# Four attention layers and two feed-forwards: the order of all stages, and the places of 25 warming products, replaced

## The diff under test

The same 864 entries stand in the list in another order. No instruction, operand, buffer or semaphore wait is added, removed or altered, and the DMA issues on their own queues keep their order. The diff below shows the start, the scores and softmax of the first quantised attention (pass 2), the gated feed-forward of batch 0, and the end; everything between is reordered in the same manner.

```diff
 SCHEDULE = """
-1clear 0clear 0ctx_turn 0stats_ctx 0aggr_ctx 0square_ctx 1restof0 0stats_x 0power_ctx 0norm_keep 0restof0 0aggr_x
-0ctx_norm 0restof0 0square_x 0norm_turn 0power_x 1restof0 0norm 0dve_take 0ctx_keep 0turn 0k 0act_take 0consts 0q0
-0k_keep0 1stats_ctx 0v 0q_keep0 1aggr_ctx 0k_keep1 1square_ctx 0q1 0v_keep 1power_ctx 1ctx_turn 1stats_x 0q_keep1
...
-0v_keep 1act_take 1dve_take 0score0 1bias 0score1 0max0 1q0 1k 1q_keep0 0clamp0 0max1 0exp0 1q1 0max2 1v 0clamp1 0max3
-1k_round 1q_widen0 0invert0 1v_round 0clamp2 1q_keep1 0exp1 1v_keep 1q_widen1 1k_part 0clamp3 0scale0 0weigh0
-1k_spread 0invert1 0exp2 0scale1 1score0 0round0 1score1 1max0 0weigh1 0flip0 1max1 0churn1of2 0exp3 0invert2 0round1
-0churn1of2 0scale2 1clamp0 0churn1of2 1max2 0weigh2 0churn1of2 0evac0 0flip1 1exp0 0invert3 0round2 0values0 0press3
-0flip2 1clamp1 0round3 1exp1 1invert0 0evac1 0flip3 1scale0 0evac2 0values1 1weigh0 0evac3 0values2 1max3 0values3 0v
-1invert1 1clamp2 1scale1 1exp2 0average 1weigh1 0out 1round0 1round1 0v_round 1invert2 1clamp3 1scale2 1exp3 1flip0
...
-0average 1score0 1score1 1max0 0out 0v 0sum 1clamp0 0stats_next 1exp0 0k 0aggr_next 1max1 0power_next 0norm 1clamp1
-0turn 0act_take 0dve_take 0bias 1max2 1exp1 0gate0 1bias 1max3 0k_keep0 1clamp2 0v_keep 1exp2 0gate1 0k_keep1 1invert0
-1invert1 1scale0 1weigh0 1invert2 0up0 1clamp3 1round0 1scale1 1weigh1 0gelu0 0up1 0gelu1 1round1 0mix0 1scale2 0mix1
-1weigh2 1flip0 0mix2 0down0 1evac0 1exp3 0mix3 1round2 0down1 1invert3 1press3 1round3 1flip1 0ff_sum 1flip2 1evac1
...
-0up0 1spin_keep1 1settle1 1out 0up1 1sum 0gelu0 1stats_next 1aggr_next 1power_next 0down0 0bias 0gelu1 1norm 1turn
-0down1 1act_take 1dve_take 1bias 1up0 0ff_sum 1up1 1gelu0 1down0 1gelu1 1down1 1ff_sum
+0stats_ctx 0ctx_turn 0aggr_ctx 0square_ctx 0stats_x 0ctx_keep 0aggr_x 0square_x 0power_ctx 0power_x 0ctx_norm
+0norm_turn 1clear 0norm 0clear 1restof0 0restof0 0norm_keep 0turn 0dve_take 0consts 1stats_ctx 0restof0 1stats_x
+1aggr_ctx 0k 1restof0 0act_take 1aggr_x 0v 1square_ctx 0k_keep0 1power_ctx 0q0 0k_keep1 0v_keep 0q1 0q_keep0 1ctx_norm
...
+0q1 0q_widen0 0v_keep 1power_next 1norm 1turn 0q_keep1 0k_part 0k_spread 1act_take 0q_widen1 1bias 1dve_take 0score0
+0score1 1q0 1k 1v 0max0 0clamp0 1q1 1q_keep0 0exp0 0max1 1k_round 0max2 1q_widen0 0max3 1v_round 0invert0 0scale0
+1k_part 1q_keep1 1k_spread 0clamp1 0weigh0 0clamp2 1v_keep 1q_widen1 0clamp3 1score0 0round0 1score1 0bias 0flip0
+0exp1 1max0 1max1 1clamp0 0invert1 0scale1 0exp2 0exp3 1clamp1 0churn1of2 0weigh1 0churn1of2 1max2 0invert2 1clamp2
+0scale2 0evac0 0round1 0values0 1exp0 0invert3 1exp1 0churn1of2 0press3 0weigh2 0churn1of2 0flip1 0round2 1exp2
+0round3 0flip2 1invert0 0flip3 0evac1 0evac2 0evac3 1invert1 0values1 0values2 0values3 1scale0 0average 1weigh0 1max3
...
+1max0 0bias 1clamp0 0sum 0stats_next 0aggr_next 0v 0power_next 0k 1max1 0norm 1clamp1 1exp0 0turn 1invert0 0k_keep0
+0act_take 0dve_take 1scale0 1max2 1clamp2 1max3 1exp1 1weigh0 1invert1 1round0 0gate0 1scale1 1exp2 0gate1 1clamp3
+0v_keep 1flip0 0bias 1invert2 0k_keep1 1weigh1 1exp3 1scale2 1weigh2 0up0 0gelu0 1round1 1flip1 1invert3 0gelu1
+1press3 1evac0 0mix0 1values0 1round2 1round3 0up1 1flip2 1evac1 0mix1 1flip3 1evac2 1evac3 1values1 0mix2 0mix3
...
+1spin1 1spin_keep1 1settle1 0up0 1out 1sum 1stats_next 1aggr_next 0gelu0 1power_next 0up1 0down0 1norm 0bias 0gelu1
+1turn 1act_take 1bias 1dve_take 0down1 1up0 1gelu0 0ff_sum 1up1 1gelu1 1down0 1down1 1ff_sum
 """.split()
```

More of the change, by code:

```diff
@@ L224 @@
 SCHEDULE = """
-1clear 0clear 0ctx_turn 0stats_ctx 0aggr_ctx 0square_ctx 1restof0 0stats_x 0power_ctx 0norm_keep 0restof0 0aggr_x
-0ctx_norm 0restof0 0square_x 0norm_turn 0power_x 1restof0 0norm 0dve_take 0ctx_keep 0turn 0k 0act_take 0consts 0q0
-0k_keep0 1stats_ctx 0v 0q_keep0 1aggr_ctx 0k_keep1 1square_ctx 0q1 0v_keep 1power_ctx 1ctx_turn 1stats_x 0q_keep1
-0mask0 1ctx_keep 1ctx_norm 0score0 0late_consts 1norm_keep 1norm_turn 0score1 0max0 1k 1aggr_x 0clamp0 1square_x 0max1
-1power_x 1mask_turn 1v 0max2 1mask_keep 0exp0 1norm 1turn 1v_keep 0clamp1 1k_keep0 1act_take 0flip0 0exp1 1dve_take
@@ L230 @@
[L230 to L244, removed]
@@ L245 @@
-1sum 0turn 1restof2 1stats_post 0act_take 0bias 1restof2 1aggr_post 0dve_take 1power_post 0k 1gain 1post 0q0 0k_round
-1stats_next 0q1 0q_keep0 0k_part 0v 1aggr_next 0q_keep1 1power_next 1norm 0v_round 0q_widen0 0k_spread 1turn 0q_widen1
-0v_keep 1act_take 1dve_take 0score0 1bias 0score1 0max0 1q0 1k 1q_keep0 0clamp0 0max1 0exp0 1q1 0max2 1v 0clamp1 0max3
-1k_round 1q_widen0 0invert0 1v_round 0clamp2 1q_keep1 0exp1 1v_keep 1q_widen1 1k_part 0clamp3 0scale0 0weigh0
-1k_spread 0invert1 0exp2 0scale1 1score0 0round0 1score1 1max0 0weigh1 0flip0 1max1 0churn1of2 0exp3 0invert2 0round1
@@ L250 @@
-0churn1of2 0scale2 1clamp0 0churn1of2 1max2 0weigh2 0churn1of2 0evac0 0flip1 1exp0 0invert3 0round2 0values0 0press3
-0flip2 1clamp1 0round3 1exp1 1invert0 0evac1 0flip3 1scale0 0evac2 0values1 1weigh0 0evac3 0values2 1max3 0values3 0v
-1invert1 1clamp2 1scale1 1exp2 0average 1weigh1 0out 1round0 1round1 0v_round 1invert2 1clamp3 1scale2 1exp3 1flip0
-1weigh2 0sum 0stats_next 0k 0aggr_next 1evac0 0power_next 0k_round 0norm 1round2 0turn 0v_keep 1flip1 0act_take
-0dve_take 0bias 0k_spread 1evac1 0q0 1invert3 0k_part 0q1 1press3 0q_keep0 0q_keep1 0q_widen0 0q_widen1 1round3
@@ L255 @@
[L255 to L259, removed]
@@ L260 @@
-0average 1score0 1score1 1max0 0out 0v 0sum 1clamp0 0stats_next 1exp0 0k 0aggr_next 1max1 0power_next 0norm 1clamp1
-0turn 0act_take 0dve_take 0bias 1max2 1exp1 0gate0 1bias 1max3 0k_keep0 1clamp2 0v_keep 1exp2 0gate1 0k_keep1 1invert0
-1invert1 1scale0 1weigh0 1invert2 0up0 1clamp3 1round0 1scale1 1weigh1 0gelu0 0up1 0gelu1 1round1 0mix0 1scale2 0mix1
-1weigh2 1flip0 0mix2 0down0 1evac0 1exp3 0mix3 1round2 0down1 1invert3 1press3 1round3 1flip1 0ff_sum 1flip2 1evac1
-1flip3 0stats_next 1values0 1evac2 1values1 0aggr_next 1evac3 1values2 0power_next 1values3 1v 0norm 1average 0turn
@@ L265 @@
[L265 to L279, removed]
@@ L280 @@
-0stats_next 1inv_denom0 0aggr_next 1first0 1total2 1spread0 1flip3 0power_next 1first1 1values0 0norm 1first2 1values1
-1total3 1first3 1spin0 0turn 1spin_keep0 1values2 1inv_denom1 0dve_take 0act_take 1spread1 1values3 1settle0 1spin1
-0up0 1spin_keep1 1settle1 1out 0up1 1sum 0gelu0 1stats_next 1aggr_next 1power_next 0down0 0bias 0gelu1 1norm 1turn
-0down1 1act_take 1dve_take 1bias 1up0 0ff_sum 1up1 1gelu0 1down0 1gelu1 1down1 1ff_sum
+0stats_ctx 0ctx_turn 0aggr_ctx 0square_ctx 0stats_x 0ctx_keep 0aggr_x 0square_x 0power_ctx 0power_x 0ctx_norm
@@ new lines @@
+0norm_turn 1clear 0norm 0clear 1restof0 0restof0 0norm_keep 0turn 0dve_take 0consts 1stats_ctx 0restof0 1stats_x
+1aggr_ctx 0k 1restof0 0act_take 1aggr_x 0v 1square_ctx 0k_keep0 1power_ctx 0q0 0k_keep1 0v_keep 0q1 0q_keep0 1ctx_norm
+1square_x 1ctx_turn 0q_keep1 1power_x 1norm_turn 0late_consts 0mask0 1norm_keep 0score0 1ctx_keep 1norm 0score1 0max0
+1mask_turn 1mask_keep 0clamp0 1turn 0exp0 0max1 0max2 1act_take 0clamp1 0clamp2 1v 1k 1dve_take 0max3 0exp1 1v_keep
+1q0 1k_keep0 0exp2 1k_keep1 0flip0 1q1 1q_keep0 0clamp3 1q_keep1 0flip1 0first0 0total0 0total1 0exp3 0denom0 0flip2
@@ new lines @@
+1mask0 0inv_denom0 0spread0 0total2 1score0 1score1 1max0 0first1 0first2 0flip3 0values0 0values1 0values2 1clamp0
+1max1 0total3 1clamp1 0denom1 0first3 1max2 1exp0 0inv_denom1 1total0 0spin0 0spin_keep0 1exp1 1flip0 0values3 1clamp2
+1first0 1max3 0spread1 0spin1 0spin_keep1 0settle0 1clamp3 1exp2 1flip1 0settle1 0v 1exp3 0out 1total1 1first1 1denom0
+1flip2 1inv_denom0 1total2 1spread0 1total3 1flip3 1values0 1denom1 0sum 1values1 1inv_denom1 0stats_post 1spread1
+0aggr_post 1first2 1spin0 0v_keep 0k 0square_post 1first3 1values2 1spin_keep0 1spin1 1spin_keep1 1values3 0k_keep0
@@ new lines @@
+1settle0 1v 0power_post 1settle1 0post 1out 0turn 0act_take 0k_keep1 1sum 0dve_take 1k 0q0 0q1 1stats_post 1aggr_post
+1square_post 0q_keep0 0mask1 1v_keep 0q_keep1 1k_keep0 1power_post 1post 0mask3 1k_keep1 0mask0 0mask2 1turn 1act_take
+1dve_take 0score0 0score1 1q0 0max0 0clamp0 0max1 1q_keep0 1q1 0clamp1 1mask1 1mask0 0max2 1q_keep1 0exp0 1mask3 0max3
+0exp1 1mask2 1score0 1score1 0bias 0flip0 0clamp2 0flip1 1max0 0clamp3 0exp2 0flip2 0exp3 0evac0 1max1 1clamp0 1clamp1
+0flip3 1exp0 0evac1 1exp1 0evac2 0values0 0values1 0evac3 1max2 0values2 1flip0 0lift0 1clamp2 0values3 0back0 0lift1
@@ new lines @@
+1max3 0back1 1clamp3 1evac0 0denom0 0denom1 1flip1 0inv_denom0 1values0 1exp2 1flip2 1exp3 0inv_denom1 0share0 0share1
+1evac1 0attend 0att_keep 1flip3 1values1 1lift0 1evac2 0out 1evac3 1back0 1values2 0sum 1denom0 0stats_post 1values3
+1lift1 0restof2 0restof2 1back1 1inv_denom0 0aggr_post 0gain 1share0 0power_post 0post 1bias 1denom1 0stats_next
+1restof2 1inv_denom1 0aggr_next 1share1 1attend 0power_next 1att_keep 0norm 0turn 0act_take 1out 0dve_take 0q0
```

(34 more changed lines are left out.)

## What the kernel has to compute

```python
x = rmsnorm(x + attn0(rmsnorm(x), rmsnorm(ctx)) @ Wo)        # L0
x = layernorm(x + attn1(x, ctx) @ Wo, g, b)                  # L1, integer mask as weights
# L2: q, k, v and the probabilities rounded to 8 bits
x = x + quantised_attn(ln1(x), ln1(x)) @ wo
x = x + quantised_attn(ln2(x), ctx) @ wo
a, g = split(ln3(x) @ ff_w1); x = x + (a * gelu(g)) @ ff_w2
# L3
x = x + attn(ln1(x), ctx) @ ow
x = x + attn(ln2(x), ln2(x), mask) @ ow
x = x + gelu(ln3(x) @ w1 + b1) @ w2
```

```python
fq = lambda x, d, zp: (clip(round(x / d) + zp, 0, 255) - zp) * d
sim  = einsum('bhid,bhjd->bhij', fq(q, dq, 128), fq(k, dk, 128)) * SCALE
attn = softmax(sim)
out  = einsum('bhij,bhjd->bhid', fq(attn, dw, 0), fq(v, dv, 128))
```

## The kernel as it stood

| what | value |
|---|---|
| time, median of 3 runs | 190.76 us (189.92 to 190.8) |
| the profiled execution's slowest core (core 5) | span 196.1 us, mean granted clock 0.889 |
| the same execution, core 0 | span 188.0 us, mean granted clock 0.964 |
| busy on the slowest core: PE, DVE, ACT, POOL | 169.6, 135.4, 117.4, 39.9 us |
| busy on core 0: PE, DVE, ACT, POOL | 160.1, 135.3, 116.9, 39.9 us |

### Its profile

The page is one execution under the profiler, slowest core; times in us unless marked ns, Lnnn a source line. Parts: engine busy times, 40 slices in busy tenths (PEclk is TensorE's granted clock), DMA queues, the critical chain, the costliest instruction groups (busy, mean ns, idle before and its releaser), DMA issues.

```text
span 196.1 us, 3784 instructions; the slowest of 8 cores (181.8 to 196.1 us)
## 1 busy us (share of the span) xinstructions
PE 169.6 (86%) x1319; PEld 127.0 (65%) x1319; DVE 135.4 (69%) x428; ACT 117.4 (60%) x394; POOL 39.9 (20%) x66
## 2 busy tenths in 40 slices
PE   2598999999878379659779989999989999999994
PEld 1285676665446236436569968898666676679893
DVE  6269998699877698897975775628377678963100
ACT  0413995289316999668469902792677248984140
POOL 7111002210132235316034211100403110022100
PEclk9999999999999976996999888888888888888888
DMA  5729663359926194000000000000000000000000
GB/s 99 206 93 290 196 187 94 142 158 298 308 114 184 48 312 136 0 0 0 3 3 3 0 0 0 3 2 0 0 3 0 0 2 3 0 3 0 0 27 27
DMA packets 7306, 14.44 MB, mean 74 GB/s; under 512 B 1016, under 2 KB 5624, under 8 KB 6904
## 3 DMA queue, kind: packets, MB, share of 16 engines
q1 hardware_dynamic: 6704, 13.85, 23.5%
q10 hardware_dynamic: 584, 0.36, 0.8%
HBM read 13.95 MB, written 0.26 MB: 72 GB/s over the span
## 4 chain that ended last, share of the span: by engine, by line
PE 66%; DVE 13%; ACT 10%; DMA 4%; issue 3%; POOL 1%; ACTq 0%; DVEq 0%
PE ps L812 13%; PE ps L631 10%; PE ps L827 9%; PE ps L795 7%; PE ps L743 6%; PE ps L728 5%; ACT prob L929 5%; PE ps L664 4%; PE ps L762 4%; DMA weights<-in_attention_weights 4%; PE ps L678 2%; ACT prob L932 2%; DVE neg_max_raw L1159 2%; DVE probT L1210 2%; PE ps L711 2%
## 5 line engine op out<-in xcount | busy, mean ns | idle before, releaser
L932 ACT ACTIVATE prob<-ps,neg_max 128x128 f32<-128x128 f32 x128 | 35.0, 410 | 2.4 <-DVE neg_max L1170 1.2
L929 ACT ACTIVATE prob<-ps,neg_max,d_score 128x128 f32<-128x128 f32 x64 | 28.4, 480 | 6.0 <-DVE neg_max L1168 5.8
L1159 DVE TENSOR_REDUCE neg_max_raw<-ps 128x4 f32<-128x512 f32 x40 | 26.3, 681 | 3.0 <-PE ps L728 2.9
L812 PE MATMUL ps<-hT,w 128*128 128x128 f32 x192 | 25.8, 301 | 0.6 <-ACT hT L905 0.6
L812 PEld LDWEIGHTS ps<-hT,w 128*128 128x128 f32 x192 | 25.3, 216 | 1.4 <-issue 1.3
L1334 POOL TENSOR_TENSOR rstd<-moments,power 128x1 f32<-128x1 f32 x14 | 7.8, 558 | 65.2 <-DVE moments L1067 65.2
L631 PE MATMUL ps<-hT,weights 128*128 128x128 f32 x128 | 19.1, 298 | 1.9 <-DVE hT L1142 1.3
L743 PE MATMUL ps<-ident,prob 128*128 128x128 f32 x128 | 20.3, 296 | 0.4 <-ACT prob L932 0.4
L631 PEld LDWEIGHTS ps<-hT,weights 128*128 128x128 f32 x128 | 17.3, 207 | 4.6 <-issue 4.1
L743 PEld LDWEIGHTS ps<-ident,prob 128*128 128x128 f32 x128 | 15.3, 148 | 4.6 <-ACT prob L932 2.1
L827 PE MATMUL ps<-w,prob 128*128 128x256 f32 x64 | 17.8, 438 | 0.0
(11 more groups left out here) (134 smaller groups left out, 279.1 us busy)
## 6 DMA issues: line engine op xcount, KB each, us to landing
weights<-in_attention_weights SPq DMA_DIRECT2D x5, 768.0 KB, 9.0
w<-in_L_xattn_ff_w SPq DMA_DIRECT2D x1, 2048.0 KB, 12.2
w<-in_L_xattn_w SPq DMA_DIRECT2D x2, 1024.0 KB, 10.9
rvec<-in_row_constants SPq DMA_DIRECT2D x1, 1664.0 KB, 9.8
weights<-in_attention_weights SPq DMA_DIRECT2D x48, 32.0 KB
w<-in_L_xattn_ff_w SPq DMA_DIRECT2D x1, 1024.0 KB, 16.8
weights<-in_attention_weights SPq DMA_DIRECT2D x2, 256.0 KB, 7.4
prob<-in_ctx SPq DMA_DIRECT2D x2, 128.0 KB, 5.0
```

Of the source, the lines that this page charges most:

```text
L812: last = pe.matmul(dst[:, j * S:(j + 1) * S], w1[f.index][:, kt, c0:c0 + P], hT[b][:, kt, :], start=(kt == 0), stop=(kt == KT - 1))
L929: last = act.activation(prob[b][:, h, :], src, ACT.Exp, bias=bias, scale=d_score[:, i:i + 1], accum_out=sums[b][:, h:h + 1])
L932: last = act.activation(prob[b][:, h, :], src, ACT.Exp, bias=bias)
L1159: dve.tensor_reduce(dst[b][:, hs], heads_of(chunk_bank(b, c)), AX_X, ALU.max, negate=True).then_inc(done[b], 1)
```

## Forecast, written ahead of the run

The prediction took TensorE to bound the kernel, busy for 160.1 of 188.0 us on core 0. Its sum was 190.76 - 1.74 - 0.75 + 0.5, about 188.8 us, with a range of 185.8 to 192.0.

## Measured

Change in run time: +1.7%.

The change made the kernel slower: 193.62 us (median of 4 runs, 192.51 to 193.91) against 190.34 us (189.47 to 190.8) for the kernel before on the same chip, a ratio of 1.0174 with a 95% interval of 1.0118 to 1.0230. The forecast was 188.8 us.

What follows compares the result with a forecast made beforehand.

Steps and rivals of the forecast that it cites:

- batch 1's scores can start 69.90 - 68.16 = 1.74 us earlier: First quantised attention: moving batch 1's key spread ahead of four exps on ScalarE shortens TensorE's 3.27 us hole; 1.74 us off.
- The term for the clock: Stretch after batch 1's scores, mean granted clock 0.69: a shorter hole ahead brings back 0.5 to 1 us; 0.75 subtracted.
- The term for the rest: Middle of the kernel, each hole under 1.2 us, reshuffled both ways: 0.5 us added for new small waits.
- The last stretch: End of the kernel: TensorE's own order is identical from 0up0 on, so nothing was counted.
- The way to the other side: Quantised chunks above all: reshuffles open new holes, more time at lower clock, about 192.5 us; slower by over 0.5%: 0.26.

## Review

### Why the prediction was wrong

**It forecast 188.8 us, with a range of 185.8 to 192.0; the kernel took 193.62 us against 190.34, a ratio of 1.0174 (1.0118 to 1.0230).** The same instructions in another order left TensorE without ready work more often: on core 1 it is idle for 32.1 of 188.8 us instead of 27.3 of 185.2. Two places make most of it. At the end of attention 1 the changed list puts batch 1's last denominator, reciprocal and share on VectorE behind batch 0's post norm, and the stretch between batch 1's output products of attentions 0 and 1 grew from 21.62 to 23.30 us. With the old order of attentions 0 and 1 it came back to 21.62 us, and with only those stages and the output product moved forward in the changed kernel it came to 22.05. In the two quantised attentions together, up to batch 0's first gate product, the stretch grew from 47.22 to 49.15 us (medians over the cores). With everything before batch 1's gates in the old order it was 47.21 us; with the old order only through the first quantised attention it was 48.83; with the old order in the second quantised attention alone it was 48.22, and 1.1 us were lost just behind it. So the second quantised attention carries most of this part; its exact share stays open. Batch 1's next key product, which filled the time between batch 0's flips, now stands ahead of batch 1's output product, TensorE waits 2.24 us for a rounded probability, and behind that the clock stays at 1.2 GHz for 6.8 to 10.2 us on four of eight cores and for 3.4 on the others. That the misplaced key product is the one stage to blame is read from the two timelines; it was not moved alone.

**The step that failed: "batch 1's scores can start 69.90 - 68.16 = 1.74 us earlier", taken as 1.74 us off the kernel, with the delay of the four exps that now run behind the spread counted as nothing.** (68.16 us is the start of the first exp; by its row the query copy ended at 68.31. As the difference of two starts 1.74 us was near the 1.62 us measured.) The hole ahead of those scores had one releaser named in the trace, the spread of keys on ScalarE behind four exps. With the spread alone moved in front of them the hole did fall, from 3.27 to 1.65 us, and the kernel took 1.0017 (0.9985 to 1.0049) of its former time. The next stage of TensorE, a flip of batch 0, waited 1.94 us instead. It needs a rounding on VectorE that stands there behind the reciprocal of the next chunk, and that reciprocal waited 1.39 us for the same four exps. In the kernel before this rounding had ended 0.28 us ahead of the flip's start, so not more than that could be gained there. The removed wait was not on the path that sets the end.

**In the changed kernel even the hole did not shrink as computed.** It is 2.83 us on core 1, because the new list also starts GpSimd's scaling just as VectorE comes to two tiny clamps, which then last 1.69 us instead of 0.35. The prediction read ScalarE's order and not that of the other two engines whose results the scores need. With that collision removed by moving the scaling, the hole was 1.49 us and the kernel gained nothing (1.0245, 1.0194 to 1.0296): the same flip waited 1.90 us.

**The term for the clock had the wrong sign.** The prediction took 0.5 to 1 us back from a shorter hole. The stretch from 70 to 80 us on core 0, at a mean granted clock of 0.69 before, ran at 0.50 throughout. Up to the first gate product the time at 1.2 GHz rose from a median of 13.7 us over the cores (6.8 to 20.5) to one of 20.1 (17.1 to 23.9). Core by core it varies with the same instructions: one core before had 20.5 us too, and took 48.05 us for the quantised attentions.

**The term for the rest was far too small.** 0.5 us was set against "new small waits", since each hole in the middle was under 1.2 us before. After, there are holes of 2.83, 2.04, 2.24, 1.81 and 1.40 us on core 1; all but the 1.81 lie in the quantised attentions, where one of 3.27 us was the only one above 1.2 us. What else grew is 0.39 us in the gated feed-forward and 0.35 us in attention 5, where TensorE waits longer for exps (0.95 us in all on core 1, 0.36 before); those two were not taken apart.

**What held.** The last stretch is the same, 16.20 and 16.19 us (medians). The way to the other side that the prediction named, two or three holes as large as the one removed and more microseconds at the lower clock, at 192.5 us, is what happened, with 193.62 us.

### What to carry to other kernels

In an order that merges two dependent chains, a wait named by the trace is worth its length only if the work next in line on the same engine is ready too. Before counting a wait as gain, look for the releaser of the next stage and of the one after; in four of the edits here a wait of 1.3 to 2.2 us split or moved by one stage and no time was gained. A free-standing product (keys of the next pass) can fill such a wait: as far as the two timelines show, it is best put where the other chain has its longest run through other engines, though no run here moved it alone. And where a long list is reordered, cut both timelines at the same landmarks first; the stretch of attention 1 repeated to 0.02 us over eight cores whose spans differed by many microseconds.

### What the runs showed of the hardware

VectorE instructions that overlapped GpSimd's elementwise ones became much longer. A clamp of 128x4 values, at most 242 ns before, took 1006 ns; it started 0.11 us after a GpSimd scaling of 1.10 us and ended 0.02 us after it. A norm of 128x256 took 1.12 us instead of 0.41 while a scaling of 1.04 us ran (in either kernel); a post norm 0.87 instead of 0.48. Core 1 had 3 VectorE instructions before, and 15 after, that took over 0.15 us longer than their kind's median before, in all 1.8 and 7.5 us; with that VectorE's busy time rose from 135 to 141 us. Eight reductions out of PSUM that overlapped GpSimd kept their 0.65 to 0.69 us. The page "SBUF — State Buffer" in the Trainium skill, section "Who interferes with whom", has the cause as one pair of ports that the two engines share under an exclusive lock, and that a reduction never contends for it. The trace agrees with both, by the clamp's end and by the reductions, and shows that an instruction on 4 values per partition waits as well. Taking the largest of these collisions away was worth nothing to the end.

More time at the lower clock cost less than half of its length. Over the two quantised attentions the changed kernel's cores with 23.9 us at 1.2 GHz needed 49.8 us and those with 17.1 us needed 48.0: 1.8 us for 6.8, where by an estimate from the two levels a TensorE that never waits would lose 3.4. In the kernel before a core with 20.5 us needed 48.05 us and one with 6.8 us needed 46.20. These cores ran the same instructions in the same execution.

A third level of the granted clock, 0.81, came on some cores: on two of the kernel before for the last 90 us, elsewhere, in the changed kernel too, for 7 to 15 us near the end. The last stretch, from batch 1's output product of attention 5 to the end, took 16.2 us at 1.00 and 17.9 to 18.4 us where nearly all of it was at 0.81.
